# Second layer as three products of rounded parts and remainders, a new order of the step, and context parts off VectorE

**Profile.** One profiled execution on the slowest core, in us unless ns is written; L12 is line 12 of the kernel. 1 busy time (PEld: TensorE's weight loads), 2 busy tenths in 40 slices (PEclk: granted clock), 3 DMA queues, 4 the chain that ended last, 5 costly groups with the idle time before them and its releaser, 6 DMA issues.

```text
span 440.8 us, 10408 instructions; the slowest of 8 cores (434.9 to 440.8 us)
## 1 busy us (share of the span) xinstructions
PE 415.8 (94%) x4165; PEld 358.4 (81%) x4165; DVE 313.6 (71%) x665; ACT 216.7 (49%) x473; POOL 122.9 (28%) x206
## 2 busy tenths in 40 slices
PE   6798999999999999999999999999998999999996
PEld 6787888888888978888888878788877878977785
DVE  4589577878777787878787787778672346998432
ACT  4433445546363637546473737365443453625450
POOL 6333224314132225313142334223110210710100
PEclk9988999999999999999999999999999999999999
DMA  7499999989689899859798889939984240200000
GB/s 168 125 222 271 211 273 264 223 233 195 228 185 282 183 260 261 192 175 239 222 204 270 168 254 230 219 92 247 293 199 129 57 161 1 97 1 1 0 1 19
DMA packets 40183, 77.72 MB, mean 176 GB/s; under 512 B 4856, under 2 KB 24520, under 8 KB 40136
## 3 DMA queue, kind: packets, MB, share of 16 engines
q1 hardware_dynamic: 39304, 76.43, 67.0%
q10 hardware_dynamic: 832, 0.63, 0.6%
HBM read 58.43 MB, written 18.62 MB: 175 GB/s over the span
## 4 chain that ended last, share of the span: by engine, by line
PE 67%; DVE 17%; ACT 9%; issue 3%; DMA 2%; SPq 1%; POOL 0%; DVEq 0%; ACTq 0%
PE psum L1480 11%; PE psum L1359 9%; PE psum L1446 7%; PE psum L1591 7%; PE psum L1428 7%; PE psum L1609 6%; ACT prob L697 6%; DVE mx L943 5%; PE psum L1407 4%; PE psum L1488 2%; DMA e<-in_L_xattn_Wv 2%; PE psum L1675 2%; PE psum L1740 1%; PE psum L1720 1%; DVE marked L1202 1%
## 5 line engine op out<-in xcount | busy, mean ns | idle before, releaser
L943 DVE TENSOR_REDUCE mx<-psum 100x4 f32<-100x1444 f32 (+1 forms) x72 | 106.7, 1491 | 19.0 <-PE psum L1407 18.7
L697 ACT ACTIVATE prob<-psum 120x800 f32<-120x800 f32 (+1 forms) x96 | 75.3, 844 | 25.7 <-PE psum L1428 25.7
L1428 PE MATMUL psum<-qstack,kstack 128*122 128x200 f32 x384 | 56.4, 283 | 1.0 <-ACT prob L697 0.2
L1428 PEld LDWEIGHTS psum<-qstack,kstack 128*122 128x122 f32 x384 | 48.4, 186 | 4.9 <-ACT prob L697 3.6
L1480 PE MATMUL psum<-e 128*128 128x256 f32 x208 | 50.8, 386 | 0.8 <-issue 0.8
L1480 PEld LDWEIGHTS psum<-e 128*128 128x128 f32 x208 | 37.5, 190 | 7.1 <-issue 3.0
L1359 PE MATMUL psum<-wctx,cparts 128*122 128x256 f32 x240 | 41.5, 304 | 0.9 <-DVE cparts L226 0.7
L1446 PE MATMUL psum<-prob,v 120*32 120x100 f32 (+1 forms) x1536 | 37.1, 250 | 1.8 <-issue 1.8
L1446 PEld LDWEIGHTS psum<-prob,v 120*32 120x32 f32 (+1 forms) x1536 | 33.1, 109 | 4.6 <-issue 2.7
L543 POOL TENSOR_TENSOR qm<-qT,pairmask 128x400 f32<-128x400 f32 x16 | 13.9, 870 | 82.0 <-DVE qT L932 82.0
L1359 PE MATMUL psum<-cparts,wctx 128*128 128x362 f32 x160 | 34.8, 349 | 1.0 <-DVE kparts L924 0.9
(11 more groups left out here) (262 smaller groups left out, 746.8 us busy)
## 6 DMA issues: line engine op xcount, KB each, us to landing
kstack<-kout SPq DMA_DIRECT2D x48, 362.0 KB, 7.4
kout<-kparts SPq DMA_DIRECT2D x16, 724.0 KB, 9.3
qstack<-qout SPq DMA_DIRECT2D x48, 200.0 KB, 5.0
e<-in_w1T SPq DMA_DIRECT2D x16, 512.0 KB, 4.6
e<-in_w SPq DMA_DIRECT2D x16, 512.0 KB, 6.2
qout<-qparts SPq DMA_DIRECT2D x16, 400.0 KB, 7.9
ctx<-in_ctxT SPq DMA_DIRECT2D x15, 361.0 KB, 8.9
xs<-in_x SPq DMA_DIRECT2D x6, 200.0 KB
```

The lines of the kernel that those rows point to most:

```text
L697: nc.scalar.activation(prob[0:MSIZE[mc], mc, 8 * h:8 * h + 8, :].rearrange("p (g j) s -> p g (j s)", g=2), psum[0:MSIZE[mc], 2 * h:2 * h + ...
L943: nc.vector.reduce_max(mx[:, 4 * q + 2 * c + a:4 * (q + heads):4], psum[0:S, q:q + heads, 0:M], AX.X).then_inc(quad_free, 1)
L1428: last = nc.tensor.matmul(bank(2 * h + q // 2, 4 * S, parts=MWIDE)[:, 2 * S * (q % 2):2 * S * (q % 2) + 2 * S], kstack[:, b % 2, q, h, chu ...
```

**Old kernel.**

| | before |
|---|---|
| median of 3 runs | 442.03 us (441.15 to 442.39) |
| profiled execution, its own time | 442.48 us |
| its span on the slowest core | 440.8 us |
| PE busy | 415.8 us, 94% |
| DVE busy | 313.6 us, 71% |
| ACT busy | 216.7 us, 49% |
| POOL busy | 122.9 us, 28% |
| chain that ended last | PE 67%, DVE 17%, ACT 9%, issue 3%, DMA 2% |

**Computes.**

```python
x = x + tanh(g_xattn[0]) * L0_xattn(layernorm(x), ctx)     # all 16 sequences
x = x + tanh(g_ffn[0])   * L0_ffn(layernorm(x))            # batch statistics over all sequences, top-k experts
x = x + tanh(g_xattn[1]) * L1_xattn(layernorm(x), ctx)     # 8 heads of 64
x = x + tanh(g_ffn[1])   * einsum(einsum(x, w1), w2)       # 8 experts (w1 and w2 multiplied first)

def L0_xattn(x, y):                                        # 16 heads of 16
    q = x @ Wq + bq;  k = y @ Wk + bk;  v = y @ Wv + bv
    attn = softmax(q k^T / 4);  out = attn @ v
    h = relu(out @ W1 + b1)                                # first layer, 256 -> 512
    return h @ W2 + b2                                     # second layer, 512 -> 256
```

**Patch.**

- The second layer of t = 1 to 12 is twelve fp32r products of `hThi`, `hTlo`, `w2hi`, `w2lo` in place of four float32 ones. ScalarE rounds hT in each step, GpSimd subtracts; w2 is split once, in step 1.
- The context tiles are two rounded and two remainders, each pair by one instruction, on ScalarE and on GpSimd. `split_mix` on VectorE is gone. The weights' rows are laid out to match (one more ScalarE rounding for each of the three column groups); a product still has five passes.
- TensorE's step: the first `scores` of b+2 stand at the end of step b, ahead of the Gram product and the value products; `tscores(b, 0)` stands right behind the first layer, the second layer behind `tscores(b, 1)`; the first expert product and the first values move. The other engines and the DMA queue follow. The last two steps are written out.
- The stores of queries and keys are issued ahead of the expert loads; `dynamic_dma_scratch_size=1024` is given to make room.

The diff, cut: of the loops of ScalarE, VectorE and TensorE (in this order) only the lines after the change are shown.

```diff
...
-        PASSES = [(0, 0), (0, 1), (1, 0), (2, 2), (3, 3)]
+        PASSES = [(0, 0), (0, 2), (1, 0), (3, 1), (2, 3)]
...
-            nc.scalar.activation(cparts[:, 0, :], context(n, 0), ACT.Identity).then_inc(hi, 1)
-            nc.scalar.activation(cparts[:, 3, :], context(n, 1), ACT.Identity).then_inc(hi, 1)
+            nc.scalar.activation(cparts[:, 0:2, :], context(n), ACT.Identity).then_inc(hi, 1)
         def split_lo(pool, n, hi, lo):
-            pool.wait_ge(hi, 2 * n + 2)
-            nc.gpsimd.tensor_tensor(cparts[:, 1, :], context(n, 0), cparts[:, 0, :].bitcast(F32), ALU.subtract).then_inc(lo, 1)
-        def split_mix(dve, n, hi, mix):
-            dve.wait_ge(hi, 2 * n + 2)
-            nc.vector.scalar_tensor_tensor(cparts[:, 2, :], cparts[:, 3, :].bitcast(F32), negupper[:], context(n, 1), ALU.mult,
-                                           ALU.add).then_inc(mix, 1)
+            pool.wait_ge(hi, n + 1)
+            nc.gpsimd.tensor_tensor(cparts[:, 2:4, :], context(n), cparts[:, 0:2, :].bitcast(F32), ALU.subtract).then_inc(lo, 1)
         wstage = e1[:, 1].rearrange("p a n -> p (a n)").rearrange("p (k n) -> p k n", k=2)
...
-            engine.tensor_tensor(wctx[0:64, 3, cols], staged[0:64, 1, :], wctx[0:64, 2, cols].bitcast(F32),
+            engine.tensor_tensor(wctx[0:64, 3, cols], staged[0:64, 1, :], wctx[0:64, 3, cols].bitcast(F32),
...
                         next_context(b + 3)
                         load_query_stacks(b + 1)
                         load_key_stacks(b + 1)
+                    if 1 <= b < B - 2:
+                        store_queries(b + 2)
+                        store_keys(b + 2)
                     if b in HOSTS and HOSTS.index(b) + 2 < B:
                         load_experts(HOSTS.index(b) + 2)
...
+                    if b - 1 in ROUNDED_Y:
+                        pool.wait_ge(h_hi, b - ROUNDED_Y[0])
+                        nc.gpsimd.tensor_tensor(hTlo[:], hT[:], hThi[:].bitcast(F32), ALU.subtract).then_inc(h_lo, 1)
                     if finish:
                         root2(b - 1)
...
+                        pool.wait_ge(w2_parts, 1)
+                        nc.gpsimd.tensor_tensor(w2lo[:], w2s[:], w2hi[:].bitcast(F32), ALU.subtract).then_inc(w2_parts, 1)
...
-                    nc.scalar.activation(wctx[:, 2, cols], staged[:, 1, :], ACT.Identity).then_inc(wparts_ready, 1)
+                    nc.scalar.activation(wctx[:, 3, cols], staged[:, 1, :], ACT.Identity).then_inc(wparts_ready, 1)
+                    nc.scalar.activation(wctx[64:128, 2, cols], staged[64:128, 1, :], ACT.Identity).then_inc(wparts_ready, 1)
...
+                def drain_hidden(t):
+                    act.wait_ge(tail_full, tail("hT", t) + 1)
+                    for k in range(4):
+                        last = nc.scalar.activation(hT[:, k, :], bank(7, 4, S)[:, k, :], ACT.Relu, bias=b1s[:, k:k + 1])
+                    last.then_inc(tail_free, 1)
+                def round_hidden(t):
+                    act.wait_ge(tail_free, tail("hT", t) + 1)
+                    need(act, h_lo, t - ROUNDED_Y[0])
+                    nc.scalar.activation(hThi[:], hT[:], ACT.Identity).then_inc(h_hi, 1)
...
+                for b in STEPS[:-1]:
                     attend, peak, project, prepare, finish = stages(b)
                     t = b - 1
+                    drain_o(t)
                     if project:
                         drain_xT(b + 2)
+                    if t == 0:
+                        act.wait_ge(mlp_loaded, NMLP)
+                    drain_oT(t)
                     if project:
+                        round_queries(b + 2)
+                    if project and b not in HOSTS:
                         drain_values(b + 2, 0)
+                    drain_hidden(t)
+                    exponentials(b, 0, 0)
+                    if t in ROUNDED_Y:
+                        round_hidden(t)
+                    exponentials(b, 0, 1)
+                    if project and b in HOSTS:
+                        drain_values(b + 2, 0)
                     if project:
                         round_keys(b + 2, 0)
+                    if t == B - 3:
+                        drain_tail("x2T", t, xT2[:], bank(7, 2, S))
+                    exponentials(b, 1, 0, 1)
                     if project:
                         drain_values(b + 2, 1)
                     if t == B - 3:
                         drain_tail("down", t, hidden[:, 0, :], bank(7, NEXP, parts=S))
+                    if b == 1:
+                        act.wait_ge(second_loaded, 16)
+                        nc.scalar.activation(w2hi[:], w2s[:], ACT.Identity).then_inc(w2_parts, 1)
+                    exponentials(b, 2, 0, 1)
+                    halve_normalised(t)
+                    if t < NB:
+                        nc.scalar.activation(xown[:, t, :], xl[:, 1, :], ACT.Copy, scale=0.5).then_inc(xown_ready, 1)
                     if project:
                         round_keys(b + 2, 1)
                         drain_values(b + 2, 2)
                     if prepare or b == B - 3:
...
+                for b in STEPS[:-1]:
                     attend, peak, project, prepare, finish = stages(b)
                     t = b - 1
+                    maxima(b + 1, 1)
+                    divide(t)
+                    maxima(b + 1, 2)
+                    if project:
+                        bias_queries(b + 2)
                     if b in HOSTS:
                         add_product(b, 0)
                     if b == B - 2:
                         add_product(b, 1)
+                    maxima(b + 1, 3)
+                    split(b + 1)
+                    spread(b + 1)
                     if project:
                         key_remainder(b + 2, 0)
+                    first_residual(t)
                     if prepare:
                         if b + 3 in (4, 6):
                             dve.wait_ge(x_pairs[(b - 1) // 2], 16)
                         if b + 3 >= 8 and b % 2:
                             dve.wait_ge(x_pairs[(b - 5) // 2 % 2], 16 * ((b - 1) // 4 + 1))
                         norm(b + 3, 0, ln1_stat, ln1_var)
+                    need(dve, xsum_done, t + 1)
+                    norm_apply(t, 1, ln2_rstd, xl2_ready)
                     if t == B - 3:
                         dve.wait_ge(tail_full, tail("qf", t) + 1)
                         nc.vector.tensor_tensor(qall[:, :, 0:S], bank(7, 4, S), bqfs[:].unsqueeze(2).broadcast_to([128, 4, S]),
                                                 ALU.add).then_inc(tail_free, 1)
                     if project:
                         key_remainder(b + 2, 1)
+                    remainder(t)
                     if prepare:
                         next_apply(b + 3)
                     if b in HOSTS and b < B - 2:
                         add_product(b, 1)
+                    if b < B - 2:
+                        maxima(b + 2, 0)
+                    dve.wait_ge(tail_full, tail("gram", t) + 1)
+                    if t == 0:
+                        nc.vector.tensor_copy(gram[:], bank(7, 2, D)).then_inc(tail_free, 1)
+                    else:
+                        nc.vector.tensor_tensor(gram[:], bank(7, 2, D), gram[:], ALU.add).then_inc(tail_free, 1)
...
+                def second_layer(t):
+                    open_tail("y", t)
+                    if t in ROUNDED_Y:
+                        pe.wait_ge(w2_parts, 2)
+                        pe.wait_ge(h_lo, t - ROUNDED_Y[0] + 1)
+                        for k in range(4):
+                            nc.tensor.matmul(bank(7, D, parts=S), hThi[:, k, :], w2hi[:, k, :], start=k == 0, stop=False)
+                            nc.tensor.matmul(bank(7, D, parts=S), hThi[:, k, :], w2lo[:, k, :], start=False, stop=False)
+                            last = nc.tensor.matmul(bank(7, D, parts=S), hTlo[:, k, :], w2hi[:, k, :], start=False, stop=k == 3)
+                    else:
+                        if t == 0:
+                            pe.wait_ge(second_loaded, 16)
+                        for k in range(4):
+                            last = nc.tensor.matmul(bank(7, D, parts=S), hT[:, k, :], w2s[:, k, :], start=k == 0, stop=k == 3)
+                    last.then_inc(tail_full, 1)
...
+                for b in STEPS[:-2]:
                     t = b - 1
+                    project = b + 2 < B
+                    scores(b + 1, 1)
+                    if project:
+                        transpose_x(b + 2)
+                    transpose_o(t)
+                    if project:
+                        queries(b + 2)
+                    scores(b + 1, 2)
+                    transpose_back(t)
                     if b in HOSTS:
                         expert_product(b, 0)
+                    scores(b + 1, 3)
+                    if project and b not in HOSTS:
+                        values_of(b + 2, 0)
+                    first_layer(t)
+                    tscores(b, 0)
+                    put_parts(b + 1)
```

(130 more changed lines are left out.)

256 lines of the change are left out of this document (43 added, 213 removed).

**After the run.** Change in run time: +3.2%.

The changed kernel takes 455.47 us (median of 4 runs, 454.78 to 457.52) against 441.59 us before: 1.0322 times as long, 95% interval 1.0291 to 1.0353. Forecast were 437.5 us and a faster kernel.

What follows compares the result with a forecast made beforehand. The prediction took TensorE to bound the loop, busy 24.24 of 25 us in its middle. Its terms, -2 -2 -1.5 -1 +2, summed to -4.5 us, giving 437.5 us with a range of 430.5 to 443.5.

Steps and rivals of the forecast that it cites:

- the term for the new order: In the loop, first scores ahead of the Gram and value products shorten the scores' 4.8 us wait for maxima: 2 us gained.
- The second layer as three products: Second layer in twelve steps: fp32r products take less time than the eight instructions' 1.75 us; 2 us gained.
- The detour of hT over ScalarE and GpSimd: Second layer: ScalarE rounds, GpSimd subtracts, TensorE waits where work between is too short, exponentials come later: 2 us lost.
- the strongest way to a slower kernel: Second layer's detour leaves TensorE waiting 0.5 us or more in twelve steps, fp32r saves nothing: near 445 us; slower overall 0.19.
- The context parts off VectorE: Prologue: VectorE, busy 22.35 of 25 us, loses three to four context instructions; GpSimd's remainders return a part: 1.5 us gained.
- The loop's end: At the loop's end TensorE is idle 3.1 us of 25; the written-out steps may recover 1 us.

**Why the prediction was wrong.**

The main cause: the new order of the step puts TensorE behind a chain that it did not wait for before, and in the two steps that have no expert product nothing covers that wait nor a second one, so that the clock falls too. The kernel takes 455.5 us in place of 441.6, 13.9 us more, and the fourteen steps of the loop are 13.2 us longer (279.6 us before, 292.8 after, as sums of the steps' medians). The step of the prediction that failed is the term for the new order: 2 us gained, where its new waits and the lower clock made the loop 13.2 us longer. A step is counted here from the value products of one sequence to those of the next; the usual step holds two expert products.

- **The order, in the usual step.** The prediction gave the new order a gain of 2 us, for scores that wait less for the maxima. That wait did shrink, from 4.8 to 2.9 us. What it missed is a chain that begins at the later end of the second layer: residual, statistics, root on GpSimd, normalised rows, their halving, then the rounding and the remainder of the second keys, which free the bank that the last values need. The key rounding needs none of that; it was put behind the halving in ScalarE's program, where it had stood ahead. The last values start 0.55 us late in each such step, and the step is 20.7 us in place of 20.3. The second keys now also stand only the expert product, 1.56 us, ahead of the last values, and had stood 2.44 us ahead. With the key rounding put back ahead of the halving and nothing else changed the step took 20.2 us, less than before the change, and the kernel 452.0 us. The Trainium skill, "TensorE: Matmul & The Clock Gate", in the section "Architectural detail: the array is 16× 32×32, not 1× 128×128", says "ACT/DVE are strict FIFO"; the trace agrees, with keys ready at 195.4 us, the halving begun at 195.84 and the rounding at 196.17.
- **The order, in the steps without an expert product.** The prediction treated every step alike. Steps 6 and 11 grew from 18.2 to 21.7 and 21.5 us, 6.8 of the 13.2 us. The fourth scores, with only a short transpose ahead of them, wait 1.3 to 1.4 us for the third maxima, and the Gram product, with no expert product ahead, 1.3 us for the remainder of the normalised rows at the end of the chain above. With 3.1 us of products added that nobody uses, these steps got shorter, 20.5 us.
- **The clock.** Not foreseen at all. On core 5, TensorE works 1.54 of the 3 us around such a gap, and then its granted clock is 0.50, the lower of its two levels (1.2 GHz), for the 6 us that follow. The windows of that core after the change, 264 to 276 us:

```profile
264.00:267.00 3.00, 2.71 (x64) 2.19 (x53) 1.97 (x2) 0.73 (x2) 0.73 (x1) 1.00 1.05 210
267.00:270.00 3.00, 1.54 (x15) 0.91 (x13) 2.71 (x5) 0.58 (x2) 0.05 (x1) 0.93 0.90 253
270.00:273.00 3.00, 3.00 (x17) 2.79 (x14) 2.52 (x3) 0.92 (x2) 2.29 (x3) 0.50 1.05 237
273.00:276.00 3.00, 3.00 (x16) 3.00 (x16) 0.25 (x1) 0.95 (x5) 0.22 (x1) 0.50 1.09 222
```

  Where the clock stayed up (core 3, step 11, with 1.55 of 3 us worked around the same gap, 266 to 269 us) the same step took 20.1 us; in step 6 of that core, with the granted clock at 0.92 on the mean, 21.7. So about 1.6 us of the growth of such a step come with the clock, and the other 1.9 us (20.1 against 18.2) with the new order and its waits. The Trainium skill, "TensorE: Matmul & The Clock Gate", "Part 1: The HAM clock gate", has TensorE's clock pass at a half or in full by how busy the array was of late; the rows agree, with 0.50 after the gap on core 5, and with 1.00 in step 6 of core 3 once its gaps were filled; that three of eight cores kept the clock in step 11, with waits of the same length, shows that such a gap is not always followed by the fall.
- **The second layer as three products.** Forecast: 2 us gained. The twelve products start 0.12 us apart and take 1.43 us where four float32 ones took 1.56, so 1.6 us in twelve steps: right in size. With the float32 layer put back into the changed kernel it took 457.0 us, 1.5 us more, which is within the noise (1.0332 and 1.0322 times their kernels before); its steps sum up to 1.2 us more.
- **The detour of hT over ScalarE and GpSimd.** Forecast: 2 us lost in waits, and as the strongest way to a slower kernel 0.5 us or more in each of twelve steps, 445 us. It hardly costs: in the usual step the layer starts 0.1 us late or less, since the remainder (1.05 us on GpSimd) is ready by then, and without the detour, with the float32 layer back, the kernel was no faster. The kernel became slower, but not by this mechanism.
- **The context parts off VectorE.** Forecast: 1.5 us gained in the prologue. Alone they gave 443.2 us, 1.0016 times the kernel before: nothing gained. In their profile the first value products even started later, at 51.7 us in place of 49.6 (medians of the eight cores); on core 3 TensorE waited 1.5 us, in place of 0.3, for the rounded maxima. VectorE was busy in the prologue, but taking its context instruction away did not bring TensorE forward; what delayed the maxima was not traced.
- **The loop's end.** Forecast: 1 us gained. Step 14 takes 20.0 us in place of 19.5; what comes behind it takes 106.9 us in place of 107.9, as medians of the eight cores. Together 0.5 us gained: right in direction, and half of the size.

Added up: nine usual steps at just under 0.4 us give 3.5, steps 6 and 11 6.8, step 1 1.8, step 2 0.7, step 14 0.5, in all 13.3 us, with rounding. Step 1 gets 0.6 us shorter with either the float32 layer back or the keys rounded first (21.3 us each time); the rest of its growth was not traced. Step 2 falls to 20.2 us with the keys rounded first, so its growth comes from the same chain. With the keys rounded first and the stores of queries and keys issued late again, 448.2 us, what is left is mainly 2.9 us in each of steps 6 and 11 and 1.2 us in step 1.

**What to carry to other kernels.**

When the program of one engine is put in a new order, follow the late result through every other engine's own program: an instruction that does not need it waits all the same if it stands behind one that does, and a bank freed late stops TensorE. Read the steps that differ apart from the usual one; work that is left out of a step, such as the expert products here, is also cover, and without it waits of 1.3 us were followed by a slower clock on top. Moving work off an engine with a high busy share brings nothing where no wait names that work.

**What was not expected of the hardware.**

Adding products made a step shorter: 3.1 us of them in each of two steps brought these from 21.7 and 21.5 to 20.5 us: they filled waits of 2.6 us, and the granted clock stayed at 1.00 where it had been 0.92 on the mean of the step. Waits of 1.3 to 1.4 us, in a step that TensorE otherwise fills, were followed by the lower clock on all eight cores in step 6 and on five in step 11. The stops put down to "issue" were not expected either: 2.75 to 2.84 us in the middle of a group of products, on two of the cores with the keys rounded first. Each of these stops ended 1.38 us behind the landing of a 16 KB instruction load, and the other stops of this kind in the loop, in all eight kernels, likewise 1.0 to 1.9 us behind one.
